# Six fused layers on one core: diagonal turns of the delta rule moved behind the keys, softmax subtractions and rotation sums on GpSimd, statistics of a cross attention read from PSUM

### What does this kernel compute?

```python
x = _layernorm(x + _L1_attn_ref(x, ...))    # fourth
x = _layernorm(x + _L1_xattn_ref(x, ctx_2048, mask, ...))   # fifth
...
# fourth: 16 heads of 16 columns
q, k, v = x @ Wq, _l2norm(x @ Wk), x @ Wv
beta = 2.0 * sigmoid(x @ Wb)
q, k = _rope(q), _rope(k)
# delta rule: (1 + tril(K K^T * beta, -1)) Vn = V - K S, a triangular solve for each head
scores = einsum('bqhd,bkhd->bhqk', q, k * beta) * scale     # causal, softmax
out = einsum('bhqk,bkhd->bqhd', softmax(scores), Vn) @ Wo
# fifth: scores clipped to +-50, masked, softmax, then
delta = clip(residual_scale, 0.0, 0.3) * (ctx @ Wo.T + bo)
delta = (delta - delta.mean()) / sqrt(delta.var() + 1e-5) * ln_gamma + ln_beta
```

### Which lines change?

- *Rotation.* ScalarE no longer copies q and k. VectorE multiplies straight out of PSUM, into one of two pairs of buffers (`turns1`); GpSimd adds the two products (`rope_done`). VectorE starts a tile when the square is there (`squared`), and TensorE waits for VectorE's last product before it writes that bank again (`rope_read`). Of beta's three steps two are left.
- *Diagonals.* Both turns come after the last keys, group 0 in banks 6 and 7, group 1 right behind it; the two filler products between them go. ScalarE copies group 0 after all key products. The second of the scores waits for these copies, since it writes the same banks. SyncE brings back the inverse of group 1 first, and the solves take the groups of sequences in the order 2, 3, 0, 1.
- *Subtractions.* From the seventh half tile on (`POOL_FROM`) GpSimd subtracts the maximum.
- *Fifth layer.* Wo is multiplied by the residual scale and the scaled bias is split into three bf16 parts, once, by nine operations of VectorE ahead of the first tile; the bias is then added by one bf16 product into PSUM (`each5`, `thirds5`), and `delta_stats` reads PSUM and loses its first operation. The last two tiles have PSUM banks of their own (`sum_bank5`). ScalarE normalises the first four tiles instead of VectorE.

```diff
         flat_xt = xt.rearrange("p k n -> p (k n)")
-        turn_a, turn_b = (kp1[:, 0, k, 0:2 * D] for k in range(KC))
+        turns1 = [[kp1[:, e, k, 0:2 * D] for k in range(KC)] for e in range(2)]
         sm1 = flat_xt[:, 0:4 * D].rearrange("p (a d) -> p a d", a=2)
...
         in_order1 = flat_xt[:, 6 * D:6 * D + S]
-        FIRST_TURN = 24
+        POOL_FROM = 6
...
-        def key_slot(m, r):
-
-            n = 4 * m + r
-            return n + (2 if n >= FIRST_TURN else 0)
+        GROUP_ORDER = (2, 3, 0, 1)
         def group_units(t, q):
-            return xv1.rearrange("p (s m q) x -> p s m q x", s=GROUPS, q=4)[:, t % GROUPS, :, q, :]
+            return xv1.rearrange("p (s m q) x -> p s m q x", s=GROUPS, q=4)[:, GROUP_ORDER[t % GROUPS], :, q, :]
...
-        NORM_PARTS = ["0", "1a", "1b", "2a", "2b", "3a", "3b", "4a", "4b", "5a", "5b", "6a", "6b"]
+        NORM_PARTS = ["0", "1a", "1b", "2a", "2b", "3a", "3b", "4a", "5a", "4b", "5b", "6a", "6b"]
         norm_no = {name: n for n, name in enumerate(NORM_PARTS)}
...
             return bank(4 + 2 * (u % 2) + p)
+
+        def sum_bank5(j):
+            return bank(1 if j < NT - 2 else 2 * (j - NT + 3))
...
                 sp.wait_ge(gather_dma.sem, gather_dma.base + 48 * (part + 1))
-            for g in range(2):
+            for g in (1, 0):
                 mine = a["inverse"][g * P:(g + 1) * P]
...
                 sp.wait_ge(ti1_out[g].sem, 16)
-                if g == 0:
+                if g == 1:
...
             do(pool.tensor_copy(causal1, c["causal"]), causal_ready)
+            for j in range(NT):
+                pool.wait_ge(rope_read.sem, rope_read.base + j + 1)
+                rope_done.by(pool.tensor_tensor(out=qk1[:, j, :], in0=turns1[j % 2][0], in1=turns1[j % 2][1], op=ALU.add))
...
                                     wide(c["ident"][rows, 32 * chunk:32 * chunk + CH], 1, B * KC * 8)), unit_pool)
+            for n in range(POOL_FROM, 2 * NT):
+                pool.wait_ge(mx_ready.sem, mx_ready.base + n - POOL_FROM + 1)
+                pool.wait_ge(pt_ps.sem, n - 1)
+                sm = sm1[:, n % 2, :].rearrange("p (h t) -> p h t", t=S)
+                do(pool.tensor_tensor(out=sm, in0=raw1(W_ORDER[n]).rearrange("p (h t) -> p h t", t=S),
+                                      in1=wide(mx1[:, n % 2, :], 2, S), op=ALU.subtract), sm_pool)
...
                     pe.wait_ge(pj1_sb.sem, j - 1)
+                    pe.wait_ge(rope_read.sem, rope_read.base + j - 1)
...
                     keys_by_keys(j - 1)
-                if j == FIRST_TURN // 4:
-                    pe.wait_ge(gather_dma.sem, gather_dma.base + 48)
-                    pe.wait_ge(ti1_blank.sem, ti1_blank.base + 1)
-                    for n in range(FIRST_TURN, FIRST_TURN + 2):
-                        free_key_bank(n)
-                    turn_diagonal(0, [n % 6 for n in range(FIRST_TURN, FIRST_TURN + 2)])
-            keep_clock(2, 6)
+            pe.wait_ge(gather_dma.sem, gather_dma.base + 48)
+            pe.wait_ge(ti1_blank.sem, ti1_blank.base + 1)
+            turn_diagonal(0, (6, 7))
...
                     pe.wait_ge(parity_act.sem, parity_act.base + j - 3)
+                if n == 1:
+                    pe.wait_ge(nd1_sb.sem, nd1_sb.base + 2)
...
                 chunk, group = divmod(t, GROUPS)
+                group = GROUP_ORDER[group]
                 if t in (0, GROUPS // 2):
-                    pe.wait_ge(tst1_in[t // 2].sem, 16)
+                    pe.wait_ge(tst1_in[group // 2].sem, 16)
...
                 pe.wait_ge(ot5_sb.sem, j + 1)
-                if j >= 1:
+                if 1 <= j < NT - 2:
                     pe.wait_ge(y5_read.sem, j)
+                elif j >= NT - 2:
+                    pe.wait_ge(s5_ready.sem, 2 * j + 2)
+                pe.matmul(sum_bank5(j)[:, 0:D], each5[0:96, :], thirds5[0:96, :], start=True, stop=False)
                 for k in range(KC):
-                    last = pe.matmul(bank(1)[:, 0:D], ot5[:, j % 2, k, :], x1["wo"][:, k, :],
-                                     start=(k == 0), stop=(k == KC - 1))
+                    last = pe.matmul(sum_bank5(j)[:, 0:D], ot5[:, j % 2, k, :], x1["wo"][:, k, :],
+                                     start=False, stop=(k == KC - 1))
...
                 act.wait_ge(pj1_ps.sem, j + 1)
-                act.activation(qk1[:, j, :], bank(2 + 2 * (j % 2)), ACT.Copy)
                 if j >= 2:
                     act.wait_ge(ss_part.sem, j - 1)
-                act.activation(sq1[:, j % 2, :], bank(2 + 2 * (j % 2))[:, D:2 * D], ACT.Square)
+                squared.by(act.activation(sq1[:, j % 2, :], bank(2 + 2 * (j % 2))[:, D:2 * D], ACT.Square))
...
                     ft_sb.by(last)
-                if j == FIRST_TURN // 4 + 1:
-                    for half in range(2):
-                        act.wait_ge(nd1_ps.sem, nd1_ps.base + half + 1)
-                        nd1_sb.by(act.activation(
-                            nd1.rearrange("p j (c i) -> p i c j", c=CHUNKS)[:, 8 * half:8 * half + 8, :, :],
-                            bank((FIRST_TURN + half) % 6).rearrange("p (i c j) -> p i c j", i=8, c=CHUNKS), ACT.Copy))
                 if j >= 1:
...
             gather_last.by(act.activation(na1[64:96, 0, B * KC - 4:, :], na1[64:96, 2, B * KC - 4:, :], ACT.Copy))
+            for half in range(2):
+                act.wait_ge(nd1_ps.sem, nd1_ps.base + half + 1)
+                nd1_sb.by(act.activation(
+                    nd1.rearrange("p j (c i) -> p i c j", c=CHUNKS)[:, 8 * half:8 * half + 8, :, :],
+                    bank(6 + half).rearrange("p (i c j) -> p i c j", i=8, c=CHUNKS), ACT.Copy))
...
             copy_out5(NT - 1)
+            ln_sqrt("5a", 0, 4)
             ln_sqrt("4b", FIRST5, NT)
-            ln_sqrt("5a", 0, 4)
-            copy_xt(4, range(0, 4))
+            act.wait_ge(less_mean.sem, 4)
+            for j in range(4):
+                normalise_x([j])
+                if j >= 2:
+                    copy_xt(4, [j - 2])
+            copy_xt(4, range(2, 4))
...
             for j in range(NT):
-                dve.wait_ge(pj1_sb.sem, j + 1)
+                dve.wait_ge(squared.sem, squared.base + j + 1)
                 do(dve.tensor_reduce(rk1[:, j, :], sq1[:, j % 2, :].rearrange("p (h c) -> p h c", c=DH1), AX.X,
...
                     do(dve.tensor_scalar(rk1, rk1, 1e-6, None, ALU.add), ss_ready)
-                src, ta, tb = (v.rearrange("p (h c) -> p h c", c=DH1) for v in (qk1[:, j, :], turn_a, turn_b))
+                if j == 1:
+                    dve.wait_ge(k5_out.sem, 16)
+                    dve.wait_ge(v5_out.sem, 16)
+                if j >= 2:
+                    dve.wait_ge(rope_done.sem, rope_done.base + j - 1)
+                ta, tb = (v.rearrange("p (h c) -> p h c", c=DH1) for v in turns1[j % 2])
+                src = bank(2 + 2 * (j % 2)).rearrange("p (h c) -> p h c", c=DH1)
                 dve.tensor_tensor(out=ta, in0=src, in1=wide(c["cos1"], 1, 2 * H1), op=ALU.mult)
...
                 do(dve.tensor_tensor(out=tb[:, :, half:DH1], in0=src[:, :, 0:half],
-                                     in1=wide(c["sin1"][:, half:DH1], 1, 2 * H1), op=ALU.mult))
-                do(dve.tensor_tensor(out=qk1[:, j, :], in0=turn_a, in1=turn_b, op=ALU.add))
+                                     in1=wide(c["sin1"][:, half:DH1], 1, 2 * H1), op=ALU.mult), rope_read)
             dve.wait_ge(ss_std.sem, 1)
...
             dve.wait_ge(bz_exp.sem, 1)
-            do(dve.tensor_scalar(beta1, beta1, 1.0, None, ALU.add))
+            do(dve.tensor_scalar(beta1, beta1, 1.0, 0.5, ALU.add, ALU.mult))
             do(dve.reciprocal(beta1, beta1))
-            do(dve.tensor_scalar(beta1, beta1, 2.0, None, ALU.mult))
+            dve.wait_ge(rope_done.sem, rope_done.base + NT)
...
             do(dve.tensor_scalar(bo5, x1["bo"], scale5[:, 0:1], None, ALU.mult))
+            do(dve.tensor_scalar(x1["wo"], x1["wo"], scale5[:, 0:1], None, ALU.mult))
+            do(dve.memset(each5, 1.0 / 32))
+            do(dve.tensor_copy(thirds5[0:96, :], bo5[0:96, :]))
+            for first in (32, 64):
+                for at in range(first, 96, 32):
+                    rows = slice(at, at + 32)
+                    do(dve.tensor_tensor(out=bo5[rows, :], in0=bo5[rows, :], in1=thirds5[rows, :], op=ALU.subtract))
+                    do(dve.tensor_copy(thirds5[rows, :], bo5[rows, :]))
...
                 dve.wait_ge(y5_ps.sem, j + 1)
-                do(dve.scalar_tensor_tensor(out=delta5[:, j, :], in0=bank(1)[:, 0:D],
-                                            scalar=scale5[:, 0:1], in1=bo5, op0=ALU.mult, op1=ALU.add), y5_read)
-                do(dve.bn_stats(stats[:, j, :], delta5[:, j, :]))
+                do(dve.bn_stats(stats[:, j, :], sum_bank5(j)[:, 0:D]))
                 do(dve.bn_aggr(mean_var[:, j, :], stats[:, j, :]))
-                do(dve.scalar_tensor_tensor(out=delta5[:, j, :], in0=delta5[:, j, :], scalar=mean_var[:, j, 0:1],
```

(15 more changed lines are left out.)

40 lines of the change are left out of this document (26 added, 14 removed).

### What did one profiled run look like?

One profiled execution on the slowest core, in us unless ns is written; L12 is line 12 of the kernel. 1 busy time (PEld: TensorE's weight loads), 2 busy tenths in 40 slices (PEclk: granted clock), 3 DMA queues, 4 the chain that ended last, 5 costly groups with the idle time before them and its releaser, 6 DMA issues.

```text
span 1009.4 us, 19505 instructions
## 1 busy us (share of the span) xinstructions
PE 943.3 (93%) x7768; PEld 608.2 (60%) x7768; DVE 526.8 (52%) x1062; ACT 372.7 (37%) x778; POOL 206.3 (20%) x254
## 2 busy tenths in 40 slices
PE   9999899999899999999888898888899999999995
PEld 4765543333359999997457687756554554554553
DVE  2689788898451110102882787868643232233235
ACT  2434536676623323233475378243330000000002
POOL 6021100000021322212144901830101121112111
PEclk9979999999999999999997799999799999999998
DMA  6000320000156555643241401130114113323001
GB/s 216 2 2 1 142 121 2 2 2 2 40 196 253 175 192 174 193 158 122 104 49 23 127 1 40 48 151 2 52 33 112 50 46 95 95 95 95 1 1 42
DMA packets 28843, 82.18 MB, mean 81 GB/s; under 512 B 10188, under 2 KB 17516, under 8 KB 22692
## 3 DMA queue, kind: packets, MB, share of 16 engines
q1 hardware_dynamic: 26548, 74.91, 22.8%
q0 software_dynamic: 2208, 6.03, 1.9%
HBM read 70.65 MB, written 8.55 MB: 78 GB/s over the span
## 4 chain that ended last, share of the span: by engine, by line
PE 62%; DVE 22%; issue 8%; ACT 3%; DMA 3%; SPq 1%; POOL 0%; DVEq 0%; ACTq 0%; POOLq 0%
PE psum L1219 8%; PE psum L1231 8%; DVE arena L2273 5%; PE psum L1662 5%; PE psum L1462 3%; PE psum L1650 3%; PE psum L924 3%; PE psum L1694 2%; PE psum L1628 2%; PE psum L1108 2%; PE psum L1666 2%; DVE arena L2190 2%; DVE arena L2189 2%; PE psum L1698 1%; PE psum L1391 1%
## 5 line engine op out<-in xcount | busy, mean ns | idle before, releaser
L2121 ACT ACTIVATE arena<-psum 128x512 f32<-128x512 f32 (+1 forms) x32 | 19.0, 595 | 216.2 <-PE psum L1666 216.2
L1922 ACT ACTIVATE arena<-psum,arena 128x128 f32<-128x128 f32 x184 | 52.6, 368 | 109.3 <-PE psum L1219 68.7
L2273 DVE TENSOR_REDUCE arena<-psum 128x2 f32<-128x512 f32 x128 | 82.4, 688 | 13.3 <-PE psum L1054 11.9
L1662 PE MATMUL psum<-arena 128*128 128x512 f32 (+1 forms) x192 | 89.2, 599 | 0.0
L848 POOL TENSOR_TENSOR arena<-arena 128x512 f32<-128x512 f32 (+1 forms) x32 | 40.6, 1270 | 229.4 <-ACT arena L2121 229.4
L1219 PE MATMUL psum<-arena 128*128 128x128 f32 x736 | 86.0, 275 | 0.3 <-ACT arena L1914 0.3
L1219 PEld LDWEIGHTS psum<-arena 128*128 128x128 f32 x736 | 84.1, 192 | 0.6 <-ACT arena L1914 0.6
L1231 PE MATMUL psum<-arena 128*128 x368 | 83.3, 380 | 0.0
L2717 DVE TENSOR_TENSOR arena<-psum,arena 128x512 f32<-128x512 f32 x32 | 22.1, 692 | 111.7 <-issue 99.8
L1899 ACT ACTIVATE arena<-psum 128x1024 f32<-128x1024 f32 x64 | 65.5, 1026 | 33.2 <-PE psum L1076 30.0
L2416 DVE COPY arena<-psum 128x256 f32<-128x256 f32 x23 | 9.8, 425 | 122.6 <-PE psum L1198 122.6
(11 more groups left out here) (365 smaller groups left out, 1778.4 us busy)
## 6 DMA issues: line engine op xcount, KB each, us to landing
arena<-in_w SPq DMA_DIRECT2D x31, 1024.0 KB, 8.9
arena<-in_experts SPq DMA_DIRECT2D x8, 1248.0 KB, 6.5
arena<-mixed SPq DMA_DIRECT2D x16, 256.0 KB
arena<-mixed SPq DMA_DIRECT2D x8, 512.0 KB, 9.0
arena<-returned SPq DMA_DIRECT2D x8, 256.0 KB, 5.0
kept<-arena SPq DMA_DIRECT2D x2, 1024.0 KB, 7.9
arena<-kept SPq DMA_DIRECT2D x2, 1024.0 KB, 6.6
arena<-arena SPq DMA_DIRECT2D x11, 128.0 KB, 4.7
```

Of the source, the lines that this page charges most:

```text
L1662: pe.matmul(out, e[w][:, k, :], xe6[:, half, k, :], start=(k == 0), stop=False)
L1922: last = act.activation(hidt[:, r % 2, ic * P:(ic + 1) * P], bank(n)[:, i * P:(i + 1) * P], ACT.Gelu, bias=b1_tile[:, r % 4, ic:ic + 1])
L2273: ax_max.by(dve.tensor_reduce(nmx[:, b % 2, :, h], bank(u % 2).rearrange("p (t s) -> p t s", t=2), AX.X, ALU.max, negate=True))
```

### What were the times without the change?

| | us |
|---|---|
| median of 3 runs | 1008.82 (1006.14 to 1010.19) |
| profiled execution | 1011.24 |
| its span | 1009.4 |

### What did the forecast say?

TensorE was taken as the bound, so only its waits or shorter stretches count: -8.4 (keys, including rotation's -0.7) and -4.8 (second cross attention) make -13.2, 995.6 us as median; range 988.5 to 1002.5.

### What happened to the run time?

The kernel now needs 1.6% less time.

The changed kernel takes 991.77 us (median of 4 runs, 988.67 to 994.29) beside 1007.48 us for the kernel before on the same chip: 0.9835 of the time, 95% interval 0.9806 to 0.9864. That is 14.5 to 16.6 us faster; the forecast said 13.2, 995.6 as median, range 988.5 to 1002.5; the range that it gave for its own mechanism alone, 992 to 999, is just missed. The profiled run took 992.71 us with a span of 990.9.

A forecast was written before the change was run, and what follows sets the result against it.

The forecast's parts named there:

- its own mechanism alone: Whole kernel: the summed gains without any rival, 995.6 us as median, range 992 to 999, chance 0.60.
- Rotation, -0.7: First turn of heads: its 0.71 us wait for VectorE goes, the filler product stays as limit; -0.7 us.
- Diagonals behind the last keys: Keys to scores: both turns run back to back from 535.3, scores at 549.3 instead of 557.73; -8.4 including 0.7.
- Clock eats the gain of the keys: Rival, scores after 14 us of turns: low clock costs up to 13.4 more, about 1009, no change; chance 0.07.
- The halves of the inverse: Before the solves: VectorE's half ready at 561.2, GpSimd's at 562.5, both before they are needed; cost 0.
- the cover of some 8 us: Solves: slack for GpSimd's half of the inverse, read from 567, needed only with the third solved group.
- GpSimd's subtractions, worth 0: Solves: TensorE is saturated, so VectorE's time freed by ten subtractions gains 0; each takes 1.27 us on GpSimd.
- The first four subtractions beside GpSimd's copies, 0 and at most +3: Solves: third and fourth fall beside GpSimd's two long copies, readers come two iterations later; 0, at most +3 us.
- Second cross attention, -4.8: Its loop gains 1.4 us, the 0.31 wait goes, and the gate starts at 709.5 instead of 714.31; -4.8 us.
- The filler becomes the bound: Ahead of the gate: filler ends at 707.3, first four normalisations ready beside its end, transposes and copies take 2.2.
- The clock helps too: Rival: full clock in gate's second half and shared experts saves some 3.3, solves' start 1.7; 990.6 us, chance 0.13.
- VectorE has 1.6 to spare ahead of the gate's second half: Gate: VectorE's last normalisations at 711.2, first half's products end at 712.8, so the second half does not wait.

The follow-up runs named there:

- the second one: The whole change unaltered, measured and profiled once more against the kernel before: 993.72 us, 0.9856.
- the fourth kernel: The kernel before with only GpSimd's ten subtractions of the maximum added: 1009.46 us, 1.0001.

### Why was the prediction right?

Its times of the kernel before become those of the new profile by taking off 2.17, since the filler ahead of the heads began that much earlier (505.54 for 507.71), for reasons ahead of the change.

- **Rotation, -0.7.** -0.9 in the trace; the filler is the bound.
- **Diagonals behind the last keys.** Turns forecast at 535.3 - 2.2 = 533.1, measured 533.18; scores at 549.3 - 2.2 = 547.1, measured 547.13. That the pace of ScalarE's copies sets the end of the keys, and that both turns then run back to back, was the right reading.
- **Clock eats the gain of the keys.** It did not. Of the eight scores only the first ran wholly at low clock, where before the first two did.
- **The halves of the inverse.** VectorE's ended at 559.06 (forecast 561.2 - 2.2 = 559.0), GpSimd's at 560.70 (562.5 - 2.2 = 560.3). No solve waited, and the old order would have done too. But the cover of some 8 us was mis-sized. The write of GpSimd's half took 6.4 us to land, where the forecast took 2.9; its read left at 570.47 and not at 567 - 2.2 = 564.8, and landed 4.2 later, at 574.7. The third solved group, which needs it, began at 576.41: 1.7 us to spare in this profile, some 7 in the second one. SyncE's issues in the changed kernel:

```profile
564.09 1.36 SPq L663 DMA_DIRECT2D inverse<-arena  x1
...
570.47 0.37 SPq L667 DMA_DIRECT2D arena<-inverse  x1
```

- **GpSimd's subtractions, worth 0.** Right in the fourth kernel, in which no subtraction's delay reached TensorE. One takes 1.04 us, where 1.27 was taken from the like row.
- **The first four subtractions beside GpSimd's copies, 0 and at most +3.** 0 in this profile, but the reason given, two iterations of slack, does not hold: with the keys' part alone 4.12 us on VectorE became 0.80 us of waiting in the solves and half a us behind. In the changed kernel it went well by the moment. VectorE and GpSimd there:

```profile
572.61 0.69 DVE L2554 TENSOR_TENSOR arena<-arena 128x512 f32<-128x512 f32 x1
...
575.55 1.76 DVE L2554 TENSOR_TENSOR arena<-arena 128x512 f32<-128x512 f32 x1
```

```profile
569.16 7.61 POOL L816 COPY arena<-arena 32x4096 f32<-32x4096 f32 x2
```

One subtraction starts 0.14 us ahead of the end of the first copy (569.16 + 3.59 = 572.75) and takes 0.69, the next meets only the last 1.2 us of the second copy. That was luck: in the kernels with less filler and with the old order of groups, whose solves have GpSimd's subtractions too, the third subtraction took 3.49 and 4.08 us and TensorE waited 0.22 and 0.20 us for VectorE. That this cost less there than the 1.6 us of the keys' part alone may be the worth of GpSimd's subtractions; no run separates it. The upper end of the range was the place for this, and it was in it.
- **Second cross attention, -4.8.** -6.1 in the first pair of profiles, -5.7 in the mean. The loop gained what was said: from third to last value product 18.71 before, 17.36 after, -1.35 for 1.4. The mis-sized term is the one behind it, the wait of 0.31 that goes: from the last value product to the second filler it took 8.97 before (694.74 to 703.71) and takes 7.06 now, -1.9. The value product before, in TensorE's timeline:

```profile
694.74 1.13 PE L1563 MATMUL psum<-arena 128*64 128x34 f32 x32 [1.50 <-ACT arena L2076]
```

Two output products of 1.03 us had taken 1.62 and 1.77 there, with the granted clock below full; in the kernel of the keys' part alone, where they took 1.03 and 1.11, waits of 0.41 and 0.67 stood instead, 8.39 in all. The forecast saw only the wait of one execution. No run takes the pieces of this part (bias in PSUM, banks, ScalarE's normalisations) one by one; what each is worth is read from the trace alone.
- **The filler becomes the bound.** Nearly: ScalarE's normalisation ends 0.3 us behind it. Filler to gate is 2.64 shorter (10.60 to 7.96), where the forecast had 3.1.
- **The clock helps too.** This rival came in part. The gate's first half ran at full clock in all eight profiles that have the fifth layer's part with its whole filler, in none of the five without the part; the forecast had not counted that half. The second half and the start of the solves, which the rival named, were not at full clock in most. What decided it from one execution to the next stays open.
- **VectorE has 1.6 to spare ahead of the gate's second half.** It did not. VectorE itself came as forecast: its last normalisations start 54.9 us behind the start of the fifth layer (699.76 - 644.83), forecast 55.2 (711.2 - 655.98). But TensorE was done with the first half 54.1 behind that start, where the forecast had 56.8, by the earlier gate and the full clock, and waited 1.30; of the 1.6 us that the clock gave, 1.3 went back here.

```profile
699.76 1.38 DVE L2189 TENSOR_SCALAR arena<-arena 128x256 f32<-128x256 f32 x4
```

### What carries over to other kernels?

Where work that needs nothing of a slow transfer stands behind the step that waits for it, moving that step to the end can be worth the whole wait and more; here the forecast came within 0.2 us from the pace of the engine that feeds the step. Time won on an engine that is not the bound was worth nothing here even at 0.94 of its time busy, as long as its buffers gave it slack; a single long instruction of a neighbour used that slack up, so look for such instructions and cut them. Count a gain of clock only if it comes back in other executions of the same code.
